# Grouped convolution ahead of a routed feed-forward: one sample in shifted pairs of rows, or four samples as dense matmuls over 16 channels x 8 places

### What is the reference?

```python
# x: 64 samples x 64 channels x 1024 places, float32
out = conv1d(x, weight, padding=4, groups=4)          # 64 -> 64 channels, 9 taps, 16 channels a group
h = out + (c @ c_weight.T)[:, :, None] + bias[None, :, None]
# router: reads each row of h (1024), and one ratio for each sample
ratio = mean(abs(h[:, 19:, :])) / (mean(abs(h[:, :19, :])) + 1e-8)
gate_scores = softmax(concat([h, ratio]) @ gate_w + gate_b)   # 3 experts
top_val, top_idx = top_k(gate_scores, 2)              # weights by row, experts by the first row of a sample
expert(e) = f_e(h @ w1[e] + b1[e]) @ w2[e] + b2[e]    # f: tanh, gelu, silu; 1024 -> 1024 -> 1024
result = x + sum of the two chosen experts, weighted
```

### What was edited?

The host now lays x out as `xs`: for each of four groups of 16 channels, 128 rows are 16 channels x 8 places within a block, and 129 columns are the blocks of 8 places (the padding included). A block of outputs (16 channels x 8 places) needs two neighbouring blocks of inputs, so the nine taps become two dense 128x128 matrices for each group, built by the host (`taps`). One matmul of 512 columns now covers 128 blocks of four samples. The bias and the projected condition are added by one more matmul into the same bank. VectorE transposes each bank straight from PSUM in blocks of 32x32 into `ht`; w1 and the gate weights are permuted by the host to the order this leaves. The gate logits become 16 matmuls for four samples on the hi and lo parts of `ht`, and go through memory (`logits_park`) to have one sample in a row. VectorE takes the sums of absolute values, ScalarE rounds, and GpSimd subtracts for `x_lo`. x is loaded once, not twice. Four of the 16 copies of x to the output are issued during the convolution and twelve in group 0, which adds onto rows of x and not of the output. Each unit of w1 and w2 lies flat in memory, 4 KB to a row. The routing steps of group 0 are placed one to three units later.

```diff
...
+            def load_x(q):
+                for a in range(2):
+                    sp.dma_start(x_raw[:, q % 2, 2 * XW * a:2 * XW * (a + 1)].rearrange("p (b n) -> p b n", b=2),
+                                 xs[4 * q + 2 * a:4 * q + 2 * a + 2].rearrange("b p n -> p b n")).then_inc(x_in[(2 * q + a) % 4], 16)
+            def store_h(q):
+                sp.wait_ge(ht_done, 4 * q + 4)
+                sp.dma_start(h_park[4 * q:4 * q + 4].rearrange("b p n -> p b n"),
+                             ht[:, q % 2].rearrange("p (b k) c -> p b (k c)", b=4)).then_inc(h_out[q % 2], 16)
...
+            def copy_x(i):
+                sp.dma_start(out[COPY * i:COPY * (i + 1)].rearrange("b c l -> (b c) l"),
+                             x[COPY * i:COPY * (i + 1)].rearrange("b c l -> (b c) l")).then_inc(x_copied, 16)
+            sp.dma_start(t_raw, taps).then_inc(s_taps, 16)
+            load_x(0)
+            load_x(1)
+            for q in range(QUADS):
+                if 1 <= q < QUADS - 1:
+                    sp.wait_ge(x_lo_done, 2 * q)
+                    load_x(q + 1)
+                if q >= 1:
+                    store_h(q - 1)
+                if q >= 2:
+                    store_logits(q - 2)
+                if q == EARLY_Q + 1:
+                    load_logits(EARLY)
+                if q in CONV_COPIES:
+                    copy_x(CONV_COPIES.index(q))
+                if q == EARLY_Q + 4:
+                    sp.wait_ge(early_routed, 2)
+                    for par in range(2):
+                        sp.wait_ge(h_out[par], 16 * (EARLY // 8))
+                    load_h(0)
+                    e = sp.value_load(table[0:1, NSLOT:NSLOT + 1], min_val=0, max_val=E - 1)
+                    for u in range(RING):
+                        load_w(e, u)
+            store_h(QUADS - 1)
+            store_logits(QUADS - 2)
...
+                    if first and u + len(CONV_COPIES) < B // COPY:
+                        copy_x(u + len(CONV_COPIES))
...
+            def split_x(q, a):
+                half = slice(2 * XW * a, 2 * XW * (a + 1))
+                pool.wait_ge(x_hi_done, 2 * q + a + 1)
+                pool.tensor_tensor(x_lo[:, q % 2, half], x_raw[:, q % 2, half], x_hi[:, q % 2, half].bitcast(f32), ALU.subtract).then_inc(x_lo_done, 1)
...
+            for q in range(1, QUADS):
+                for a in range(2):
+                    split_x(q, a)
...
+            def split_ht(q, a):
+                half = slice(2 * KC * a, 2 * KC * (a + 1))
+                act.wait_ge(ht_done, CONV_GROUPS * (q + 1))
+                if q:
+                    act.wait_ge(gate_mm, q)
+                act.activation(hg_hi[:, half, :], ht[:, q % 2, half, :], ACT.Copy).then_inc(hg_hi_done, 1)
+            def keep_logits(q):
+                act.wait_ge(gate_mm, q + 1)
+                if q >= 2:
+                    act.wait_ge(logits_out[q % 2], 16 * (q // 2))
+                act.activation(logit_out[:, q % 2, :], bank[GATE_BANK + q % 2][0:2 * E, 0:4 * C], ACT.Copy).then_inc(logits_done, 1)
...
+            for q in range(QUADS + 1):
+                if q >= 2:
+                    keep_logits(q - 2)
+                if q < QUADS - 1:
+                    for a in range(2):
+                        split_x(q + 1, a)
+                if q >= 1:
+                    for a in range(2):
+                        split_ht(q - 1, a)
...
+            def turn(q, g):
+                dve.wait_ge(conv_mm, CONV_GROUPS * q + g + 1)
+                if g == 0 and q >= 2:
+                    dve.wait_ge(h_out[q % 2], 16 * (q // 2))
+                    dve.wait_ge(hg_lo_done, 2 * (q - 1))
+                    dve.wait_ge(stat_done, 2 * (q - 1))
+                dve.transpose(ht[:, q % 2, :, CG * g:CG * (g + 1)], bank[g][:, :]).then_inc(ht_done, 1)
+            def split_ht(q, a):
+                half = slice(2 * KC * a, 2 * KC * (a + 1))
+                dve.wait_ge(hg_hi_done, 2 * q + a + 1)
+                dve.tensor_tensor(hg_lo[:, half, :], ht[:, q % 2, half, :], hg_hi[:, half, :].bitcast(f32), ALU.subtract).then_inc(hg_lo_done, 1)
+            def strength(q, a):
+                rows_of = slice(0, VIS) if a == 0 else slice(VIS, C)
+                dve.wait_ge(ht_done, CONV_GROUPS * (q + 1))
+                ins = dve.tensor_reduce(stat[:, 4 * q:4 * q + 4, a], ht[:, q % 2].rearrange("p (b k) c -> p b k c", b=4)[:, :, :, rows_of],
+                                        AX.XY, ALU.add, apply_absolute_value=True)
+                ins.then_inc(stat_done, 1)
...
+                for a in range(2):
+                    if q < QUADS:
+                        turn(q, a)
+                    if q >= 1:
+                        split_ht(q - 1, a)
+                for a in range(2):
+                    if q < QUADS:
+                        turn(q, 2 + a)
+                    if q >= 1:
+                        strength(q - 1, a)
+                if q == EARLY_Q + 1:
                     dve.wait_ge(fold_mm, 1)
+                    dve.wait_ge(s_logits, 16)
                     dve.wait_ge(s_gl, 32)
                     dve.wait_ge(consts, 1)
                     choose(bank[6], EARLY)
...
+            def conv(q, g):
+                if q:
+                    pe.wait_ge(ht_done, CONV_GROUPS * (q - 1) + g + 1)
+                elif g == 0:
+                    pe.wait_ge(t_lo_done, 1)
+                if g == 0:
+                    pe.wait_ge(x_lo_done, 2 * q + 2)
+                for h in range(2):
+                    for i, (a, b) in enumerate(((t_hi, x_hi), (t_hi, x_lo), (t_lo, x_hi))):
+                        at = b[:, q % 2, :].rearrange("p (b g u) -> p b g u", b=4, g=CONV_GROUPS)[:, :, g, h:h + BLOCKS]
+                        pe.matmul(bank[g][:, :], a[:, 2 * g + h, :], at, start=(h + i == 0), stop=False)
+                if q + g == 0:
+                    pe.wait_ge(shift_done, 1)
+                    pe.wait_ge(pick_done, 1)
+                at = pick_b[:, 4 * q:4 * q + 4].unsqueeze(2).to_broadcast([P, 4, BLOCKS])
+                pe.matmul(bank[g][:, :], shift[:, g, :], at, start=False, stop=True).then_inc(conv_mm, 1)
+            def gates(q):
+                pe.wait_ge(hg_lo_done, 2 * q + 2)
+                if q == 0:
+                    pe.wait_ge(gate_done, 1)
+                if q >= 2:
+                    pe.wait_ge(logits_done, q - 1)
+                for k in range(KC):
+                    for i, t in enumerate((hg_hi, hg_lo)):
+                        last = pe.matmul(bank[GATE_BANK + q % 2][0:2 * E, 0:4 * C], gate_w[:, i, k, :],
+                                         t[:, :, :].rearrange("p (b k) c -> p b k c", b=4)[:, :, k, :],
+                                         start=(k + i == 0), stop=(k == KC - 1 and i == 1))
+                last.then_inc(gate_mm, 1)
...
+            for q in range(QUADS):
+                for g in range(CONV_GROUPS):
+                    conv(q, g)
+                if q == EARLY_Q + 1:
                     pe.wait_ge(consts, 1)
-                    pe.wait_ge(stat_saved, EARLY)
+                    pe.wait_ge(stat_done, 2 * EARLY_Q)
                     sums(bank[6], EARLY)
-                if j == 2:
+                if q == EARLY_Q + 2:
                     pe.wait_ge(pick_in, 1)
                     count(SEL, EARLY)
-                conv_step(EARLY_AT * 4 + j, j)
-            pe.wait_ge(row_in, 1)
-            pe.matmul(bank[6][:, 0:SLOTS], ones[0:EARLY, :], route[0:EARLY, ROW:ROW + SLOTS], start=True, stop=True).then_inc(row_mm, 1)
-            with pe.Fori(EARLY_AT + 1, B // 4) as it:
-                for j in range(4):
-                    conv_step(it * 4 + j, j)
-            conv_step(B, None)
+                if q == EARLY_Q + 3:
+                    pe.wait_ge(row_in, 1)
+                    pe.matmul(bank[6][:, 0:SLOTS], ones[0:EARLY, :], route[0:EARLY, ROW:ROW + SLOTS], start=True, stop=True).then_inc(row_mm, 1)
+                if q >= 1:
+                    gates(q - 1)
...
+    pad = _np.pad(x, ((0, 0), (0, 0), (4, 4)))
+    xs = pad.reshape(B, CONV_GROUPS, CG, BLOCKS + 1, 8).transpose(0, 2, 4, 1, 3).reshape(B, P, XW)
+    taps = _np.zeros((CG, 8, CONV_GROUPS, 2, 8, CG), x.dtype)
+    for o in range(8):
+        for h in range(2):
+            for r in range(8):
+                if 0 <= 8 * h + o - r < K:
+                    taps[:, o, :, h, r, :] = conv_w.reshape(CONV_GROUPS, CG, CG, K)[:, :, :, 8 * h + o - r].transpose(2, 0, 1)
...
+    w1 = by_place(a["L0_ffn_w1"]).reshape(E, P, KC, KC, P).transpose(0, 3, 1, 2, 4).reshape(E, KC, P, KC * P)
+    w2 = a["L0_ffn_w2"].reshape(E, 4, 2, P, 2, 512).transpose(0, 4, 1, 3, 2, 5).reshape(E, KC, P, KC * P)
...
```

More of the change, by code:

```diff
@@ L41 @@
 RING = 4
-XR = 4
+QUADS = B // 4
+CONV_GROUPS = C // CG
+BLOCKS = L // 8
+XW = CONV_GROUPS * (BLOCKS + 1)
+EARLY_Q = EARLY // 4
+COPY = 4
 def past(n, k):
@@ L130, in build @@
         with conv_mem:
[L131 to L153, removed]
+            x_raw = cb("x_raw", [P, 2, 4 * XW])
```

(127 more changed lines are left out.)

327 lines of the change are left out of this document (105 added, 222 removed).

### What did one profiled run look like?

The page is one execution under the profiler, slowest core; times in us unless marked ns, Lnnn a source line. Parts: engine busy times, 40 slices in busy tenths (PEclk is TensorE's granted clock), DMA queues, the critical chain, the costliest instruction groups (busy, mean ns, idle before and its releaser), DMA issues.

```text
span 1781.2 us, 30704 instructions
## 1 busy us (share of the span) xinstructions
PE 1746.6 (98%) x8848; PEld 1547.0 (87%) x8848; DVE 1304.9 (73%) x2088; ACT 1009.9 (57%) x1549; POOL 114.2 (6%) x226
## 2 busy tenths in 40 slices
PE   7999998999999999999999999999999999999998
PEld 5888777798898898898898898898898898998897
DVE  5878868786866866866866866866866866866886
ACT  4444446464664664664664664665665665654664
POOL 1111103310000000000000000000000000000000
PEclk9999999999999999999999999999999999999999
DMA  7988889776776776776776775776766766766885
GB/s 202 275 253 255 253 258 291 210 203 187 200 202 186 201 201 186 202 200 186 202 199 185 205 197 186 206 195 186 207 195 184 210 195 183 211 185 181 245 252 166
DMA packets 304504, 370.80 MB, mean 208 GB/s; under 512 B 16252, under 2 KB 205012, under 8 KB 304084
## 3 DMA queue, kind: packets, MB, share of 16 engines
q1 hardware_dynamic: 303988, 369.98, 72.0%
q10 hardware_dynamic: 480, 0.40, 0.1%
HBM read 315.79 MB, written 71.30 MB: 217 GB/s over the span
## 4 chain that ended last, share of the span: by engine, by line
PE 85%; DMA 6%; DVE 4%; issue 2%; SPq 2%; ACT 1%; DVEq 0%; ACTq 0%
PE bank L1062 40%; PE bank L1050 38%; PE bank L966 6%; DMA x_raw<-in_x_dram 4%; DVE junk_l L622 1%; DMA w_raw<-in_L_ffn_w_dram 1%; PE bank L975 1%; DMA gate_row<-in_L_ffn_gate_w_dram 1%; DVE w_lo L848 1%; ACT x_hi L457 0%; DVE ht L612 0%; DMA h_park<-ht 0%; SPq L239 0%; DVE h_lo L844 0%; SPq L210 0%
## 5 line engine op out<-in xcount | busy, mean ns | idle before, releaser
L501 ACT ACTIVATE w_hi<-w_raw 128x1024 fp32r<-128x1024 f32 x368 | 390.2, 1061 | 393.6 <-PE bank L1062 333.8
L848 DVE TENSOR_TENSOR w_lo<-w_raw,w_hi 128x1024 fp32r<-128x1024 f32 x361 | 440.7, 1222 | 202.0 <-ACT w_hi L501 201.7
L1050 PE MATMUL bank<-h_hi,w_hi 128*128 128x384 f32 (+1 forms) x1472 | 483.5, 328 | 4.9 <-DVE h_lo L844 2.3
L1050 PE MATMUL bank<-h_lo,w_hi 128*128 128x384 f32 (+1 forms) x1472 | 482.8, 328 | 0.0
L1050 PE MATMUL bank<-h_hi,w_lo 128*128 128x384 f32 (+1 forms) x1472 | 482.7, 328 | 0.0
L1062 PE MATMUL bank<-w_hi,act_lo 128*128 128x512 f32 x1056 | 421.7, 399 | 0.0
L1062 PE MATMUL bank<-w_hi,act_hi 128*128 128x512 f32 x1056 | 415.4, 393 | 1.9 <-DVE w_lo L848 1.9
L1062 PE MATMUL bank<-w_lo,act_hi 128*128 128x512 f32 x1056 | 416.7, 395 | 0.0
L1050 PEld LDWEIGHTS bank<-h_hi,w_hi 128*128 128x128 f32 x1472 | 276.9, 188 | 7.2 <-issue 4.8
L1050 PEld LDWEIGHTS bank<-h_lo,w_hi 128*128 128x128 f32 x1472 | 277.0, 188 | 0.9
L1050 PEld LDWEIGHTS bank<-h_hi,w_lo 128*128 128x128 f32 x1472 | 277.0, 188 | 0.0
(11 more groups left out here) (189 smaller groups left out, 1471.6 us busy)
## 6 DMA issues: line engine op xcount, KB each, us to landing
w_raw<-in_L_ffn_w_dram SPq DMA_DIRECT2D x368, 512.0 KB, 4.2
h_raw<-h_park SPq DMA_DIRECT2D x132, 256.0 KB, 3.1
acc<-out_dram SPq DMA_DIRECT2D x132, 256.0 KB, 4.4
out_dram<-acc SPq DMA_DIRECT2D x128, 256.0 KB, 3.0
x_raw<-in_x_dram SPq DMA_DIRECT2D x64, 256.0 KB, 4.9
h_park<-ht SPq DMA_DIRECT2D x64, 256.0 KB, 4.4
x_raw<-in_x_dram SPq DMA_DIRECT2D x64, 255.8 KB, 5.4
b_all<-in_L_ffn_b_dram SPq DMA_DIRECT2D x3, 512.0 KB, 6.4
```

Of the source, the lines that this page charges most:

```text
L501: act.activation(w_hi[:, r, :], w_raw[:, r, :], ACT.Copy).then_inc(w_hi_done, 1)
L848: dve.tensor_tensor(w_lo[:, r, :], w_raw[:, r, :], w_hi[:, r, :].bitcast(f32), ALU.subtract).then_inc(w_lo_done, 1)
L1050: last = pe.matmul(bank[L1_BANK + u % 2][:, 0:size(g) * C], a[:, w, k * P:(k + 1) * P], b[:, 0:size(g), k * C:(k + 1) * C], start=(k + i = ...
```

### How long did it take before?

| what | value |
| --- | --- |
| time, median of 3 (lowest, highest) | 1779.81 us (1779.69, 1779.90) |
| span of the profiled execution | 1781.2 us |
| PE busy | 1746.6 us (98%), 8848 matmuls |
| DVE busy | 1304.9 us (73%) |
| ACT busy | 1009.9 us (57%) |
| POOL busy | 114.2 us (6%) |
| DMA | 370.80 MB, mean 208 GB/s |
| chain that ended last | PE 85%, DMA 6%, DVE 4% |

### What happened to the run time?

Run time went down by 3.3%.

The changed kernel takes 1720.51 us (median of 4, 1717.62 to 1720.80) against 1779.75 us. The ratio is 0.967, interval 0.964 to 0.969: 59 us faster. That is half a microsecond above the predicted range and 34 us above the predicted time.

A forecast was written before the change was run, and what follows sets the result against it. With TensorE, VectorE and DMA nearly equal in the convolution, a round was taken at 9.2 us. 1780 less 115 (convolution) plus 19 (group 0) gave 1684 us; predicted 1686, range 1662 to 1720 us.

The forecast's parts named there:

- the main mechanism: Convolution: 28 tap and 16 gate matmuls take TensorE 8.5 us for four samples instead of 15.6.
- The rival: Convolution, from a follow-up's forecast: loading x once, 16 MB less, 60 us at 268 GB/s, brought the gain; no chance given.
- The transposes: Convolution, VectorE: four per round at 0.69 us each; at 2.7 us each the time would be about 1789 us.
- The round of four samples: Convolution: 9.2 us for four samples, with TensorE at 8.5, VectorE 7.5 and DMA 7.9 us; 147 us for 16.
- GpSimd's two pieces of `x_lo`: Convolution: GpSimd splits x in two pieces of 2.5 us per round, which was said to fit.
- early routing: Convolution: 8 us added to the 16 rounds, beside 13 us of start, for an end near 168 us.
- Group 0: First expert group: about 97 us instead of 78, costing 19 us.
- The mechanism named: Group 0: twelve 1 MB copies lie there; about 23 MB must move before unit 12's weights, 77 us at 300 GB/s.
- later groups: Groups after group 0: 66 us each with TensorE never free, nothing changed but the weights' layout in memory.

### Why was the prediction half right?

**The direction and the main mechanism were right, the time was not.** The forecast was 1686 us, between 1662 and 1720, and the kernel took 1720.5. The forecast was that TensorE's fewer columns would shorten the convolution. The kernel got 59 us faster because TensorE, which set the pace of the convolution, was given fewer matmuls: a round, the work on four samples, costs 28 matmuls of 512 columns and 16 of 256 instead of 60 of 512 and 16 transposes. With the tap matmuls of the changed kernel done twice it took 1767.9 us, nearly the 1775.1 us of the kernel before on that chip, and a round took 14.0 us instead of 10.35. The rival, that loading x once brought the gain, fell: without the second load, the kernel before took 1769.6 us against 1778.4, 9 us less, its DMA share from 60 to 100 us down from 0.90 to 0.62. Whether fewer matmuls would have brought as much with x loaded twice was not run; with a copy of 1 MB more in each round, as many bytes, the round still took 10.35 us.

**The transposes were sized right.** VectorE's 32x32 transposes of a bank were taken at a copy's 0.69 us and measured 0.70 us. The Trainium skill, in "VectorE: DVE Perf Modes", The three transpose paths, says that VectorE's transpose works in separate blocks of 32x32; the order in which this leaves the rows is what the kernel's host code permutes w1 for. The traces show only the time of the transpose, 0.70 us for 128x512.

**The round of four samples was the term that failed most.** It was put at 9.2 us, as TensorE's, VectorE's and the DMA engines' work came to 8.5, 7.5 and 7.9 us, and took 10.35, 16 to 18 us over the convolution. TensorE's sum was sound: with GpSimd's subtraction cut away TensorE was never free in an ordinary round, and the round took 8.4 us. Two things were missed.

First, VectorE's subtraction for the gates (`hg_lo`) was taken at 1.22 us, from its split of weights, and GpSimd's two pieces of `x_lo` at 2.5 us each were said to fit beside it. Here the two run at the same time, and they took turns: GpSimd's first piece ran from 66.16 to 68.58 us; VectorE's, started at 68.02, ended at 69.67; GpSimd's second ended at 71.92; VectorE's second, started at 70.22, ended at 73.00. VectorE's end 1.1 us after GpSimd's have ended (alone one takes 1.18), and GpSimd's second ends 2.3 us after VectorE's first (alone 2.42). With GpSimd's piece cut to 8 columns both subtractions took 1.2 us, the round 8.4 us, and the kernel 1695.3 us. The Trainium skill states this in "SBUF — State Buffer", Who interferes with whom: a VectorE instruction with two SBUF inputs contends with a GpSimd instruction that reads SBUF, and one with at most one SBUF input, outside the two-port modes, does not. The traces agree: transposes out of PSUM took 0.70 to 0.72 us beside GpSimd and without it, and the one sum over `ht` that fell wholly beside GpSimd, at 129.0 us, 0.73 us for 0.74.

Second, busy times were added up for each engine and no loop was followed through them. The gates of one round wait for `hg_lo`, that for `hg_hi` on ScalarE, and ScalarE first copies the logits of the gates before and rounds two pieces of x. With `ht` rounded before x the round was 9.5 us and the kernel took 1704.4 us, all work kept. The two causes overlap: either remedy takes the subtraction's delay off the path, so their 25 and 16 us can't be added.

**A stall of 14 us was not foreseen at all.** Ten early loads for group 0 took SyncE from 126 to 135 us, behind a wait for the routing, and x for the next round came behind them; ScalarE waited for it with the rounding for the gates standing behind. With these loads issued one round later TensorE still stood 11.0 us, and the kernel took 1715.8 us, no gain that can be told from the chip's. How the stall divides between issuing and bytes stays open. Eight microseconds had been set aside for early routing, which shows as one round of 14.9 us, 4.6 more than usual. Rounds (16 to 18 us), stall (14.5 us, that round against an ordinary one) and early routing (3 less) make up the 29 us by which the convolution ended later than forecast, 196.9 us for 168, to within 2 us.

**Group 0 was seen to grow, and by too little.** Forecast were 19 us, measured 27.7 (107.3 us long against 79.6). The mechanism named, 12 MB of copies among the weights, is real: with all copies in the convolution group 0 took 91.9 us, and the kernel 1704.1 us. It accounts for 15 us; the forecast gave all 19 to it. What was left out is that TensorE itself got slower: after its waits the granted clock was lower (0.71 to 0.83 in the windows from 220 to 260 us, so it was at the lower of its levels, 1.2 GHz, for part of them), and the first layer's matmuls of the group took 43.5 us for 34.6. The gates of the last round, 2 us, also moved into it. And SyncE stood from 200.3 to 216.1 us before the store of the last logits, which ScalarE copies only after a unit of weights that it waited for until 214.4 us; what that cost by itself was not measured.

**The sum.** Convolution 28 us less gained than forecast (87 for 115), group 0 9 us more lost, later groups 2.6 us gained that nobody had counted: 34 us. The terms added up to 1684 us, and the forecast was 1686 without a reason for the 2 us. The range reached 36 us over the sum; both large terms slipped towards more waiting, the convolution from adding busy times by engine, group 0 from dividing bytes by a rate.

### What carries over to other kernels?

When several engines come out over 80% busy after a change, the largest sum of busy times is a floor (here 8.5 us for a round of 10.35): follow one round through the waits, engine by engine in the order of issue, and see what stands behind what. Before a subtraction or an addition of two SBUF tiles is given to GpSimd, look at what VectorE does in those microseconds; the same instruction beside it took 1.65 to 2.8 us for 1.18. And when a stage gets shorter, ask where its background transfers go: here twelve copies cost nothing in the convolution and 15 us in the group after it.

### What did the runs show of the hardware?

- Two-input instructions of VectorE and GpSimd on SBUF excluded each other for their whole length: VectorE's subtraction took 2.78 us for 1.18, ending 1.1 us after GpSimd's, and an addition on 24x3 elements took 2.33 us beside GpSimd for 0.15 without.
- It is not always VectorE that waits. From 124.9 us GpSimd's piece took 5.88 us for 2.42, while VectorE's two subtractions, at 125.6 and 127.3 us, took 1.17 us each; GpSimd's ended 2.3 us after the second of them, nearly its whole length alone. What decides which of the two engines goes first stays open.
- With copies from memory to memory among the loads the DMA engines moved 371 to 390 GB/s (the bytes of a copy counted once) at a share of 1.00 to 1.03, in the windows from 220 to 260 us, above the 300 GB/s that the forecast used for group 0.
- After TensorE had stood 14 us, the granted clock was 0.50 in the window from 144 to 152 us and 0.72 from 152 to 160 us; the 16 gate matmuls after the stall took 3.6 us (151.76 to 155.38) for the usual 2.0.
